# An eight-stage transformer kernel on eight cores: residual sums made on TensorE, first products by token halves, full attentions by half head groups

## Chip, cores and metric

One Trainium2 chip, all 8 cores, one launch. Each core computes one sequence of 512 tokens of width 128 with its own copy of all weights, and no core speaks to another. The metric is the device time of the slowest core in microseconds.

## Reference, cut to what matters

```python
x = _layernorm(x + _L0_attn_ref(x, ...))   # A0: causal attention, 16 heads of width 8, decay by distance
x = _layernorm(x + _L0_ffn_ref(x, ...))    # M0: GEGLU experts (12, top 2) and a shared one
x = _layernorm(x + _L1_attn_ref(x, ...))   # L1: linear attention
...                                        # F1: its GELU feed-forward, inside _L1_attn_ref
x = _layernorm(x + _L1_ffn_ref(x, ...))    # T1: ternary weights, LayerNorm inside
x = _layernorm(x + _L2_attn_ref(x, ...))   # A2: full cross-attention to given keys and values
x = _layernorm(x + _L2_ffn_ref(x, ...))    # M2: SiLU experts (8 and 4 that pass x, top 2)
x = _layernorm(x + _L3_attn_ref(x, ...))   # A3: full self-attention with LoRA terms on q and v
x = _layernorm(x + _L3_ffn_ref(x, ...))    # F3: sparse-spectrum product, as one 128x128 matrix
return x
```

Each attention is softmax(q k / sqrt(8)) v for 16 heads over 512 tokens. A0 is causal, A2 and A3 are full.

## The kernel before, in words

The program is nine stages, each a block in which the five engines run lists written out by hand and meet through semaphores: A0, M0, L1, F1, T1, A2, M2, A3, F3. The 512 tokens are four tiles (t = 0 to 3) of 128. Between two stages stands a `Seam`.

**Seam** (lines 163 to 314). DVE adds the stage's result in PSUM to the kept input in SBUF, tile by tile (`add`), takes statistics (`stats`, line 200), aggregates them by halves of two tiles (line 207), adds epsilon (`widen`, line 213). POOL raises that to the power -1/2 (line 247). DVE then normalizes into `G.xs` (line 239). PE transposes the two halves (`turn`, line 256): half 0 still in the old stage, half 1 in the new one, behind the block's barrier. ACT and DVE copy the transposed halves from PSUM (lines 278, 294), or split them into a high and a low part (280, 307). `entry.wait(pe)` then holds PE until both halves are there.

**Attention** (`attention_stage`, lines 492 to 936). The heads are four groups (NG) of four (GH). PE projects eight operands, one K and one Q for each group (line 685). ACT and DVE round them, and in A2 DVE builds each (`take_operand`, line 855) and copies the four keys of group 0 (`CAST`, line 864). Values are projected at line 706 and taken by DVE (lines 878, 884). A step is one head of one tile of 128 tokens, 64 in all (16 in a group), in the order of tiles and within one of heads:
- `rows(n)`, line 727: scores of 128 queries against 512 keys in one of three banks `psR`. DVE takes their maximum (`TENSOR_REDUCE`, line 895).
- `turn_max(g)`, line 741: after the 16 steps of a group PE transposes its maxima, and DVE adds them to the queries (`take_max`, line 901).
- `columns(n)`, line 756: transposed scores with the maximum in them, in one of three banks `psC`. ACT takes their exponentials (line 623).
- `weigh(k)`, line 772: after four exponentials PE multiplies by the values. After 16 steps ACT copies the sum (`copy_out`, line 610), PE turns it back (`turn_out`, line 785), and DVE divides (lines 907, 911).

PE issues `rows` `LEAD` = 20 steps ahead of `columns`:

```python
    LEAD = NT * GH + GH
    ...
                for n in range(HEADS):
                    ...
                    if n + LEAD < HEADS:
                        rows(n + LEAD)
                    if (n + LEAD) % (NT * GH) == 2 and g + 1 < NG:
                        turn_max(g + 1)
                    columns(n)
                    if hh == 2 and k:
                        weigh(k - 1)
```

At the end O is transposed (line 831) and, in A0 and A3, multiplied by Wo (line 838). In A3 ACT takes the high part of each projected operand (line 573) and PE subtracts the low rows (`lower`, line 700).

**Expert stages** M0 and M2 (`expert_stage`): three products of 128x512 (high and low parts, lines 158 to 160) make one hidden chunk. **F1** (`gelu_stage`) makes four such chunks, then the output (line 1825). **T1** (`ternary_stage`) also folds the LoRA weights of A3 (`fold_rank`, line 449; `mix` on DVE, lines 465 to 472; `scale_mixed` on ACT, lines 477 to 482). **F3** is one product per tile (line 2152) between POOL's sum of x and the bias (line 2141) and the last seam.

## Time and profile before

| what | value |
|---|---|
| median of 3 runs | 551.93 us (550.76 to 552.13) |
| the profiled execution's own time | 555.4 us |
| its span, core 3, the slowest | 553.9 us |
| spans of the eight cores | 543.4 to 553.9 us |
| PE busy | 462.3 us (83%) |
| DVE, ACT, POOL busy | 296.8, 236.1, 116.5 us |
| stages by their first normalization (us) | A0 to 98.9, M0 to 202.0, L1 to 288.2, F1 to 308.3, T1 to 326.5, A2 to 414.5, M2 to 454.5, A3 to 541.6, F3 to the end |

The page gives for each engine the time in which it worked, and for each group of instructions what ended the idle time before it. An average says little here: the stages have different limits. So the stages are read one at a time, in the timeline (instructions in order of time, each with the idle time before it and who ended it) and in windows (busy time of each engine in a stretch, with the clock granted to TensorE as a share of 2.4 GHz: 0.50 is 1.2 GHz).

### The profile page before, as it was taken

To read this page: it belongs to the slowest core of one execution; us is meant where nothing else is said; L and a number is where in the kernel's file an instruction comes from. 1 tells how busy PE (TensorE), PEld (TensorE's weight loads), DVE (VectorE), ACT (ScalarE), POOL (GpSimd) and SP (SyncE) were. 2 spreads that over 40 slices of the span, in tenths; PEclk is the share of its full clock that TensorE was granted. 3 is DMA by queue.
4 is the path that set the end of the run, shared out by engine and by line. 5 is a ranking of instruction groups with operands and counts; after the bars stand their busy time and mean duration, and the time that the engine had idled before them with its cause. 6 is when DMAs were issued, how large, how long until landed. Compare 5 with 4: busy or idle time off the path is not lost. (4 is left out here: it accounts for less than half of the span.)

```text
span 553.9 us, 9294 instructions; the slowest of 8 cores (543.4 to 553.9 us)
## 1 busy us (share of the span) xinstructions
PE 462.3 (83%) x2596; PEld 329.2 (59%) x2596; DVE 296.8 (54%) x742; ACT 236.1 (43%) x455; POOL 116.5 (21%) x136
## 2 busy tenths in 40 slices
PE   1999996699999949999967678899958969899952
PEld 0356654588888837999866553445416954545421
DVE  2255641354445464877435568988322454988314
ACT  0445563132232226555322436266732325466730
POOL 6162000443338012000010143800010014300002
PEclk9989998599999978999996789799975997899995
DMA  5200000413253202000005206000000000000000
GB/s 151 63 2 2 1 0 2 132 41 87 86 128 97 58 20 43 2 1 2 1 1 111 67 1 155 0 1 2 0 0 1 2 0 1 1 1 2 0 1 20
DMA packets 22130, 17.80 MB, mean 32 GB/s; under 512 B 5537, under 2 KB 18480, under 8 KB 22082
## 3 DMA queue, kind: packets, MB, share of 16 engines
q1 hardware_dynamic: 21218, 16.43, 11.5%
q10 hardware_dynamic: 864, 0.79, 0.5%
q8 instruction: 24, 0.39, 0.3%
q14 instruction: 24, 0.20, 0.1%
HBM read 16.94 MB, written 0.26 MB: 31 GB/s over the span
## 5 line engine op out<-in xcount | busy, mean ns | idle before, releaser
L895 DVE TENSOR_REDUCE A_negmax<-A_psR 128x1 fp32r<-128x512 f32 (+3 forms) x192 | 110.7, 618 | 32.3 <-PE A_psR L730 18.8
L623 ACT ACTIVATE A_PT<-A_psC 128x512 f32<-128x512 f32 (+3 forms) x192 | 95.6, 549 | 70.4 <-PE A_psC L756 44.8
L727 PE MATMUL A_psR<-g_Kone,A_Qop 128*128 128x512 f32 (+3 forms) x192 | 82.2, 446 | 7.5 <-DVE A_negmax L895 3.9
L247 POOL TENSOR_TENSOR g_rstd<-g_spread,g_minus_half 128x2 f32<-128x2 f32 (+1 forms) x18 | 13.3, 738 | 332.0 <-DVE g_spread L213 311.9
L756 PE MATMUL A_psC<-A_Qop,g_Kone 128*128 128x512 f32 (+3 forms) x192 | 76.6, 420 | 2.6 <-ACT A_PT L623 2.5
L727 PEld LDWEIGHTS A_psR<-g_Kone,A_Qop 128*128 128x128 f32 x192 | 38.7, 204 | 46.8 <-issue 44.0
L1166 ACT ACTIVATE M_gate<-M_psg,gated_weights_M_b 128x512 f32<-128x512 f32 x36 | 24.8, 690 | 61.6 <-PE M_psg L160 61.6
L1374 DVE SCALAR_TENSOR_TENSOR M_act<-M_psa,gated_weights_M_b,M_gate 128x512 f32<-128x512 f32 x36 | 27.0, 751 | 44.5 <-PE M_psY L1219 31.8
L756 PEld LDWEIGHTS A_psC<-A_Qop,g_Kone 128*128 128x128 f32 x192 | 37.9, 201 | 20.0 <-issue 17.0
L772 PE MATMUL g_psX<-A_PT,A_VA 128*32 128x512 f32 (+3 forms) x384 | 46.0, 550 | 2.6 <-ACT A_PT L623 2.2
L1219 PEld LDWEIGHTS M_psY<-gated_weights_M_W,M_act 128*128 128x128 f32 x288 | 38.7, 198 | 2.9
L1219 PE MATMUL M_psY<-gated_weights_M_W,M_act 128*128 128x128 f32 x288 | 38.8, 281 | 0.0
L256 PE MATMUL g_psX<-g_ident,g_xs 128*128 128x128 f32 x32 | 10.5, 413 | 33.4 <-DVE g_xs L239 24.5
L662 POOL CAST g_Kone<-A_Kop 32x512 fp32r<-32x512 f32 x36 | 23.8, 661 | 35.7 <-ACT A_Kop L587 24.1
L1338 DVE SCALAR_TENSOR_TENSOR g_X<-M_psY,M_w,g_X 128x128 f32<-128x128 f32 x80 | 22.7, 341 | 12.8 <-PE M_psY L1219 12.3
L256 PEld LDWEIGHTS g_psX<-g_ident,g_xs 128*128 128x128 f32 x32 | 5.1, 174 | 37.6 <-issue 36.9
L907 DVE RECIPROCAL A_rden<-g_psX 128x16 f32<-128x16 f32 x12 | 3.0, 252 | 42.2 <-PE g_psX L785 42.2
L1021 POOL TENSOR_TENSOR gated_weights_M_W_low<-gated_weights_M_raw,gated_weights_M_W_high 128x768 fp32r<-128x768 f32 x12 | 22.0, 1834 | 1.7
L1219 PEld LDWEIGHTS M_psY<-experts_weights_M_W,M_act 128*128 128x128 f32 x128 | 17.5, 205 | 1.2
L1721 DVE SCALAR_TENSOR_TENSOR L_Q<-L_ex,L_re 64x512 f32<-64x512 f32 x16 | 11.0, 685 | 13.4 <-ACT L_re L1649 13.1
L1018 POOL CAST gated_weights_M_W_high<-gated_weights_M_raw 128x768 fp32r<-128x768 f32 x12 | 9.9, 825 | 36.7 <-DMA gated_weights_M_raw<-L_ffn_We 36.7
L158 PE MATMUL M_psa<-g_xT_low,gated_weights_M_W_high 128*128 128x512 f32 x36 | 17.6, 489 | 0.0
(375 smaller groups left out, 906.1 us busy)
## 6 DMA issues: line engine op xcount, KB each, us to landing
gated_weights_M_raw<-L_ffn_We SPq DMA_DIRECT2D x12, 384.0 KB, 3.9
gated_weights_M_W<-L_ffn_We SPq DMA_DIRECT2D x12, 192.0 KB, 4.2
A_raw_weights<-L_ffn_w SPq DMA_DIRECT2D x2, 512.0 KB, 7.4
experts_weights_M_W<-L_ffn_w SPq DMA_DIRECT2D x8, 128.0 KB, 6.0
M_raw_weights<-L_attn_Wq SPq DMA_DIRECT2D x1, 512.0 KB, 7.3
M_raw_weights<-L_attn_Wk SPq DMA_DIRECT2D x1, 512.0 KB, 8.2
M_raw_weights<-L_attn_Wv SPq DMA_DIRECT2D x1, 512.0 KB, 3.6
eed_forward_weights_L_Wo<-L_attn_Wo SPq DMA_DIRECT2D x1, 512.0 KB, 5.2
```

The source lines that it names most:

```text
L158: pe.matmul(out, left[0], right[1], start=start, stop=False, skip_group_check=True)
L623: act.activation(PT[k % 2][:, hh, 0:N], psC[n % BANKS][:, 0:N], ACT.Exp).then_inc(exped, 1)
L662: pool.tensor_copy(Kone[g][block(hh), hh, :], Kop[g][block(hh), :]).then_inc(keys_by_pool, 1)
L727: mm = pe.matmul(out[:, 0:N], Qop[g][:, tokens(u)], Kone[g][:, hh, 0:N], start=True, stop=not causal, skip_group_check=True)
L756: mm = pe.matmul(out[:, 0:N], Kone[g][:, hh, tokens(u)], Qop[g][:, lo:T], start=True, stop=not causal, skip_group_check=True)
L772: mm = pe.matmul(psO[block(hh), lo:T], VA[:, u, GH * g + hh, :], PT[k % 2][:, hh, 0:T - lo], start=(u == 0), stop=(u == NT - 1), tile_posi ...
L895: dve.tensor_reduce(negmax[g % 2][:, u, BLOCK * hh:BLOCK * hh + 1], psR[n % BANKS][:, 0:N], AX.X, ALU.max, negate=True).then_inc(maxed, 1)
L1021: pool.tensor_tensor(low, raw, high.bitcast(F32), ALU.subtract).then_inc(self.cut_low, 1)
L1166: act.activation(gate[n % 2][:], psg[n % 2][:], ACT.Gelu, bias=bias)\
L1219: mm = pe.matmul(psY[x % 2][:, t, :], act_[n % RING][:, t * P:(t + 1) * P], weights.second(x)[:, c, :], start=(c == 0 and t == 0), stop=(c ...
L1338: return dve.scalar_tensor_tensor(out=acc[:, t, :], in0=psY[x % 2][:, t, :], scalar=w[:, t, e:e + 1], in1=acc[:, t, :], op0=ALU.mult, op1= ...
L1374: dve.scalar_tensor_tensor(out=act_[n % RING][:], in0=psa[n % 2][:], scalar=bias, in1=gate[n % 2][:], op0=ALU.add, op1=ALU.mult)\
```

## The change

- **Sums on TensorE.** In A0, F1, A2, A3 and F3, PE puts the kept x into the PSUM banks of the result by products with the identity (`residual`, two instructions for each of four tiles), and the stage's last products add to it. DVE's four `add` fall away; statistics and normalization read PSUM (`sums`). Two tiles are announced at a time (`complete`).
- **First products by halves.** M0 and M2 (first two outputs), F1 (first two chunks) and A3 (first two operands) multiply tokens 0 to 255 when their half is there, then the other 256. T1 waits for half 0 only before its first two products.
- **Full attentions by halves of each group.** In A2 and A3 a batch is 8 steps: two heads of four tiles. `turn_max` and `take_max` run after each batch, eight times and not four, into two new tiles `Qmax`. `LEAD` is 14 and the first 12 rows are issued ahead. The value projection and `take_values` come later, `weigh` is issued at steps 11, 14, 18, 21 of a group, DVE takes A2's operands at steps 2, 5, 20, 24, 36, 40. There are four `PT` tiles for two.
- In all three attentions the last columns (from step 54, in A0 from 48) use six banks.
- T1: `fold_rank` and `mix` come first, `cross.scale` goes from DVE to POOL, ACT loads its table before `scale_mixed`. F1: `scale_signs` comes before the last Fourier copy. The seam into A3 orders tokens tile by tile (`natural` gone), which makes its copies contiguous.

```diff
-    def vector(self, dve, add):
-        G, row = self.G, self.row
+    def vector(self, dve, add=None, sums=None):
...
+        if add:
+            add(0).then_inc(G.summed, 1)
+            add(1).then_inc(G.summed, 1)
...
+    def residual(self, pe, ps):
+        G = self.G
+        for t in range(NT):
+            pe.matmul(ps(t), G.ident[:], self.row[:, t, :], start=(t % 2 == 0), stop=False, skip_group_check=True)
+    def complete(self, t, mm):
+        if t % 2:
+            mm.then_inc(self.G.summed, 2)
...
+    def scalar(self, act, before=None):
         if self.table is not None:
             act.preload_act_table(self.table)
+        if before:
+            before(act)
...
+    def wait(self, engine, i=1):
+        engine.wait_ge(self.G.x_ready, self.entered + i + 1)
...
+        halved = not causal
+        BATCH = NT * GH // 2 if halved else NT * GH
+        batches = [BATCH * (b + 1) for b in range(HEADS // BATCH)]
+        LEAD = BATCH + (6 if halved else GH)
...
+        TAKEN = 4 if crossed else 2
+        high = [m.sb(f"high{i}", [P, T], F32R) for i in range(TAKEN)]
...
+        valued = psO if halved else psR[0]
...
+        def place(n):
+            g, i = divmod(n, NT * GH)
+            if halved:
+                half, i = divmod(i, BATCH)
+                return g, i // 2, 2 * half + i % 2
+            return g, i // GH, i % GH
...
+        LAST = 54 if halved else 48
+        def column_bank(n):
+            return (psC + psR)[(n - LAST) % (2 * BANKS)] if n >= LAST else psC[n % BANKS]
...
+        OPERANDS = (2, 5, 20, 24, 36, 40)
+        WEIGH = {NT * GH * g + n: NT * g + u for g in range(NG)
+                 for u, n in enumerate((11, 14, 18, 21) if g < NG - 1 else (11, 13))}
+        FIRST = BATCH + 4
+        def sums(t):
+            return psC[1 + t // 2][:, tokens(t % 2)]
...
+        def sums(t):
+            return psC[1 + t // 2][:, tokens(t % 2)]
...
+                def project_halves():
+                    for i in range(2):
+                        entry.wait(pe, i)
+                        cols = slice(2 * P * i, 2 * P * (i + 1))
+                        for n in range(2):
+                            g, s = tiles[n]
+                            mm = pe.matmul(bank(n)[:, cols], sides[s][0][:, g, :], xT[:, cols], start=(i == 0), stop=True,
+                                           skip_group_check=True)
+                            if i:
+                                mm.then_inc(projected, 1)
...
+                    if halved:
+                        pe.wait_ge(whole_ready if crossed else op_ready, 4)
...
+                if wts.mixed:
+                    project_halves()
...
+                    if (2 if wts.mixed else 0) <= n < NB:
...
+                    if halved and n == NB:
+                        turn_max(0)
...
+                    g, u, hh = place(n)
+                    target = min(n + LEAD + 1, FIRST + 2 * n if halved else HEADS)
+                    for i in range(done, min(target, HEADS)):
+                        rows(i)
+                        if i - 2 in batches[(0 if not halved else 1):-1] and i > LEAD:
+                            turn_max(batches.index(i - 2))
+                    done = max(done, target)
+                    if n + LEAD == HEADS + 2:
+                        turn_max(len(batches) - 1)
                     columns(n)
-                    if hh == 2 and k:
-                        weigh(k - 1)
-                    if u == 1 and hh == 3 and g:
+                    if halved and n in WEIGH:
+                        weigh(WEIGH[n])
+                    if not halved and hh == 2 and n > GH:
+                        weigh(g * NT + u - 1)
+                    if g and n % (NT * GH) == (9 if halved else 7):
                         turn_out(g - 1)
+                if halved:
+                    weigh(UNITS - 2)
                 weigh(UNITS - 1)
+                pe.wait_ge(x_kept, 1)
+                leave.residual(pe, sums)
                 turn_out(NG - 1)
                 pe.wait_ge(out_scaled, NG)
-                pe.wait_ge(exped, HEADS)
-                for t in range(NT):
-                    mm = pe.transpose(psC[0][:, tokens(t)], O[:, t, :], G.ident[:])
-                mm.then_inc(o_turned, 1)
-                if not crossed:
...
+                    for t in range(NT):
+                        leave.complete(t, pe.matmul(sums(t), O[:, t, :], G.ident[:], start=False, stop=True,
+                                                    skip_group_check=True))
...
+                            take_max(0)
+                        if n == 14:
+                            take_values()
+                        if n - 1 in batches[1:]:
+                            take_max(batches.index(n - 1))
...
+                leave.vector(dve, sums=sums)
...
+                    if n < (1 if gated else 2):
+                        if n:
+                            return
+                        outs = [(psa[0], 0), (psg[0], C_)] if gated else [(psa[0], 0), (psa[1], 1)]
+                        for i in range(2):
+                            entry.wait(pe, i)
+                            cols = slice(2 * P * i, 2 * P * (i + 1))
+                            for ps, c in outs:
+                                last = products(pe, ps[:, cols], [h[:, c * P:(c + 1) * P] for h in halves],
+                                                G.xT.cut((slice(None), cols)), True, True)
+                                if i and not gated:
+                                    last.then_inc(hidden.sem, 1)
+                        if gated:
+                            last.then_inc(hidden.sem, 1)
...
+                    if c == 2:
+                        base_ready.wait(pe)
+                        leave.residual(pe, sums)
...
+                lora.fold_rank(pe, psF)
                 pe.wait_ge(wts.prepared, 9)
-                entry.wait(pe)
+                entry.wait(pe, 0)
                 hidden_of(0)
                 hidden_of(1)
+                entry.wait(pe)
...
+                leave.scalar(act, lambda act: lora.scale_mixed(act, psF))
...
+                cross.scale(pool)
...
-                cross.scale(dve)
+                lora.mix(dve, psF)
...
+                kept.wait(pe)
+                leave.residual(pe, sums)
                 entry.wait(pe)
                 for t in range(NT):
-                    mm = pe.matmul(psY[:, t, :], G.whole[:, t * P:(t + 1) * P], wts.M[:], start=True, stop=True)
-                mm.then_inc(projected.sem, 1)
+                    leave.complete(t, pe.matmul(sums(t), G.whole[:, t * P:(t + 1) * P], wts.M[:], start=False, stop=True,
...
-            seams.append(Seam(G, 7, G.X, natural=True, table=ACT.Exp))
+            seams.append(Seam(G, 7, G.X, table=ACT.Exp))
```

The order on PE shows three places. (A semaphore can stand under the name of an earlier stage that used the same number.)

PE in A2, from the last early rows to the first `columns`, before:

```order
L685 MATMUL A_psC<-g_xT_whole,middle_weights_cross_Wq 128x512 [waits A2_whole_ready]
L727 MATMUL A_psR<-g_Kone,A_Qop 128x512 [waits A2_maxed] x6
L727 MATMUL A_psR<-g_Kone,A_Qop 128x512 [waits A2_op_ready,A2_maxed]
L727 MATMUL A_psR<-g_Kone,A_Qop 128x512 [waits A2_maxed]
L727 MATMUL A_psR<-g_Kone,A_Qop 128x512 [waits A2_op_ready,A2_keys_by_pool,A2_maxed]
L741 MATMUL g_psX<-g_ident_r,A_negmax 128x128 [waits A2_maxed]
L741 MATMUL g_psX<-g_ident_r,A_negmax 128x128 x3
L727 MATMUL A_psR<-g_Kone,A_Qop 128x512 [waits A2_maxed] x4
L756 MATMUL A_psC<-A_Qop,g_Kone 128x512 [waits A2_max_in]
L727 MATMUL A_psR<-g_Kone,A_Qop 128x512 [waits A2_maxed]
L756 MATMUL A_psC<-A_Qop,g_Kone 128x512
```

and now (L807 is `rows`, L828 `turn_max`, L783 the values, L846 `columns`):

```order
L807 MATMUL A_psR<-g_Kone,A_Qop 128x512 [waits A2_keys_by_vector,A2_maxed]
L807 MATMUL A_psR<-g_Kone,A_Qop 128x512 [waits A2_maxed]
L828 MATMUL g_psX<-g_ident_r,A_negmax 128x128 [waits A2_maxed,A2_whole_ready]
L828 MATMUL g_psX<-g_ident_r,A_negmax 128x128 x3
L783 MATMUL g_psX<-middle_weights_cross_Wv,middle_weights_cross_vT 128x128 [waits A2_whole_ready]
L783 MATMUL g_psX<-middle_weights_cross_Wv,middle_weights_cross_vT 128x128 x3
L807 MATMUL A_psR<-g_Kone,A_Qop 128x512 [waits A2_maxed] x2
L846 MATMUL A_psC<-A_Qmax,g_Kone 128x512 [waits A2_max_in,A2_whole_ready]
L807 MATMUL A_psR<-g_Kone,A_Qop 128x512 [waits A2_maxed] x2
L846 MATMUL A_psC<-A_Qmax,g_Kone 128x512 [waits A2_whole_ready]
```

`turn_max` now follows ten rows, and the first `columns` twelve; before they followed 17 and 21.

PE at the end of A2, before:

```order
L756 MATMUL A_psC<-A_Qop,g_Kone 128x512 [waits A2_exped]
L772 MATMUL g_psX<-A_PT,A_VA 32x512 [waits A2_exped]
L772 MATMUL g_psX<-A_PT,A_VA 32x512 x3
L785 MATMUL g_psX<-g_ident,A_Osb 128x128 [waits A0_o_copied,A2_max_in,A0_inverted]
L785 MATMUL g_psX<-g_ident,A_Osb 128x128 x3
L831 MATMUL A_psC<-g_ident,A_O 128x128 [waits A0_inverted,A2_exped]
L831 MATMUL A_psC<-g_ident,A_O 128x128 x3
```

and now (L865 is `weigh`, L251 `residual`, L878 `turn_out`, L942 the sum):

```order
L865 MATMUL g_psX<-A_PT,A_VA 32x512 [waits A2_exped]
L865 MATMUL g_psX<-A_PT,A_VA 32x512 x3
L865 MATMUL g_psX<-A_PT,A_VA 32x512 [waits A2_exped]
L865 MATMUL g_psX<-A_PT,A_VA 32x512 x3
L251 MATMUL A_psC<-g_X,g_ident 128x128 [waits A2_x_kept]
L251 MATMUL A_psC<-g_X,g_ident 128x128 x3
L878 MATMUL g_psX<-g_ident,A_Osb 128x128 [waits A2_out_copied,A2_max_in,A0_out_scaled]
L878 MATMUL g_psX<-g_ident,A_Osb 128x128 x3
L942 MATMUL A_psC<-g_ident,A_O 128x128 [waits A0_out_scaled]
L942 MATMUL A_psC<-g_ident,A_O 128x128 x3
```

The identity products stand between the last weighing and `turn_out`.

PE in F3, before:

```order
L542 UNCONDITIONAL_BRANCH
L2145 UNCONDITIONAL_BRANCH [waits barrier_Pool_Activation_PE_DVE_SP_release]
L256 MATMUL g_psX<-g_ident,g_xs 128x128 [waits g_normed] x2
L2152 MATMUL F_psY<-late_weights_F_M,g_xT_whole 128x128 [waits g_F3_kept,g_x_ready]
L2152 MATMUL F_psY<-late_weights_F_M,g_xT_whole 128x128 x3
```

and now (L272 is `turn`, L251 `residual`, L2300 the product):

```order
L2291 UNCONDITIONAL_BRANCH [waits barrier_Pool_Activation_PE_DVE_SP_release]
L272 MATMUL g_psX<-g_ident,g_xs 128x128 [waits g_normed] x2
L251 MATMUL F_psY<-g_X,g_ident 128x128 [waits g_F3_kept,L1_numbered]
L251 MATMUL F_psY<-g_X,g_ident 128x128 x3
L2300 MATMUL F_psY<-late_weights_F_M,g_xT_whole 128x128 [waits g_x_ready]
L2300 MATMUL F_psY<-late_weights_F_M,g_xT_whole 128x128 x3
```

The identity products stand ahead of the products with x.

## Rows read from the trace of the kernel before

**Rows 1.** Windows of core 3; after the microseconds each engine's busy us, granted clock, DMA.
```profile
361.40:387.40 26.00, 25.98 (x141) 13.76 (x140) 21.72 (x36) 17.85 (x34) 0.00 (x0) 1.00 0.01 2
480.40:486.50 6.10, 6.10 (x24) 3.81 (x23) 5.19 (x9) 3.97 (x7) 0.00 (x0) 0.72 0.00 0
```

**Rows 2.** Timeline of core 3, PE and DVE in the column phase (start, us, what, [idle before <-releaser]).
```profile
361.64 2.48 DVE L895 TENSOR_REDUCE A_negmax<-A_psR 128x1 fp32r<-128x512 f32 x4 [0.58 <-PE A_psR L727]
...
371.25 0.39 PE L727 MATMUL A_psR<-g_Kone,A_Qop 128*128 128x512 f32 x1
371.48 0.40 PE L756 MATMUL A_psC<-A_Qop,g_Kone 128*128 128x512 f32 x1
...
372.85 1.06 PE L772 MATMUL g_psX<-A_PT,A_VA 128*32 128x512 f32 x8
...
392.09 0.63 PE L741 MATMUL g_psX<-g_ident_r,A_negmax 128*128 128x128 f32 x4 [0.35 <-DVE A_negmax L895]
```

**Rows 3.** Timeline, start of stage A2.
```profile
335.50 0.85 DVE L864 CAST g_Kone<-A_Kop 32x512 fp32r<-32x512 f32 x2
...
338.75 0.70 PE L727 MATMUL A_psR<-g_Kone,A_Qop 128*128 128x512 f32 x2 [1.81 <-DVE A_VA L878]
...
339.71 1.28 DVE L895 TENSOR_REDUCE A_negmax<-A_psR 128x1 fp32r<-128x512 f32 x2
...
356.01 0.63 PE L756 MATMUL A_psC<-A_Qop,g_Kone 128*128 128x512 f32 x1
```

**Rows 4.** Timeline, end of stage A2.
```profile
406.41 1.07 PE L772 MATMUL g_psX<-A_PT,A_VA 128*32 128x512 f32 x8 [0.84 <-ACT A_PT L623]
...
408.60 0.84 PE L785 MATMUL g_psX<-g_ident,A_Osb 128*128 128x128 f32 x4 [1.13 <-ACT A_Osb L610]
...
410.45 1.09 PE L831 MATMUL A_psC<-g_ident,A_O 128*128 128x128 f32 x4 [1.01 <-DVE A_O L911]
...
413.37 0.48 DVE L200 BATCH_NORM_STATS2 g_stats<-g_X 128x6 f32<-128x128 f32 x2
...
414.51 0.60 DVE L239 TENSOR_SCALAR g_xs<-g_X,g_mv,g_rstd 128x128 f32<-128x128 f32 x2
```

**Rows 5.** Timeline, stage A3: fifth pair of row products, last weighing.
```profile
472.35 0.63 PE L727 MATMUL A_psR<-g_Kone,A_Qop 128*128 128x512 f32 x2
...
531.75 1.06 PE L772 MATMUL g_psX<-A_PT,A_VA 128*32 128x512 f32 x8 [0.84 <-ACT A_PT L623]
```

**Rows 6.** Timeline, end of stage A0.
```profile
93.52 2.05 PE L838 MATMUL A_psC<-early_weights_decay_Wo,A_oT 128*128 128x128 f32 x8 [0.95 <-ACT A_oT L628]
...
98.89 0.60 DVE L239 TENSOR_SCALAR g_xs<-g_X,g_mv,g_rstd 128x128 f32<-128x128 f32 x2
```

**Rows 7.** Timeline, first and sixth product of stage M2.
```profile
418.67 0.76 PE L158 MATMUL M_psa<-g_xT_low,experts_weights_M_W_high 128*128 128x512 f32 x1 [1.36 <-DVE g_xT_low L307]
...
420.94 0.63 PE L160 MATMUL M_psa<-g_xT_high,experts_weights_M_W_low 128*128 128x512 f32 x1
```

**Rows 8.** Timeline, stage T1 and its seam.
```profile
320.12 0.69 DVE L465 SCALAR_TENSOR_TENSOR late_weights_lora_mix_q<-T_psF,e_weights_lora_same_head 128x512 f32<-128x512 f32 x1 [0.26 <-PE T_psF L449]
...
326.98 0.70 PE L256 MATMUL g_psX<-g_ident,g_xs 128*128 128x128 f32 x2 [1.38 <-DVE g_xs L239]
...
328.28 0.62 ACT L278 ACTIVATE g_xT_whole<-g_psX 128x256 f32<-128x256 f32 x1
```

**Rows 9.** Timeline, end of stage F1.
```profile
303.77 1.06 PE L1825 MATMUL F_psY<-feed_forward_weights_F_W,F_act 128*128 128x128 f32 x8
...
308.31 0.60 DVE L239 TENSOR_SCALAR g_xs<-g_X,g_mv,g_rstd 128x128 f32<-128x128 f32 x2
```

**Rows 10.** Timeline and, for line 2152, the chain of waits, stage F3.
```profile
543.55 1.26 POOL L2141 TENSOR_TENSOR g_X<-g_xs,late_weights_F_bias 128x512 f32<-128x512 f32 x1 [1.07 <-ACTq L2128]
...
545.05 2.06 PE F_psY L2152 x8
...
550.13 0.60 DVE L239 TENSOR_SCALAR g_xs<-g_X,g_mv,g_rstd 128x128 f32<-128x128 f32 x2
```

284 lines of the change are left out of this document (154 added, 130 removed).

## Prediction

> **What bounds the kernel now.** I first read the windows by stage, then in each stage that the change touches the timeline, asking at each wait which one ends last. In the attentions three stretches differ. In the middle of A2 PE is busy 25.98 of 26.00 us at the full 2.4 GHz while DVE has 21.7 of work [rows 1]: PE paces it, at 32 steps in 26.0 us or 0.81 a step. The parts agree: a row and a column product follow each other by 0.23, a weighing for four steps takes 1.06 [rows 2], so 0.46 + 0.27, and the rest is turning. At the start DVE paces: rows wait for a free bank, hence for maxima, one each 0.62 us (2.48 for four, [rows 2]), and the first column product comes only at 356.01, 17.3 us after the first row product [rows 3]. At the end no row is left for the last twenty columns and PE waits for exponentials (0.84 before the last weighing, [rows 4]). Between stages nothing overlaps: the seam's full length is on the path.
>
> **A2, working from the trace's own times.**
>
> Start. The first row product waited 1.81 us for the values [rows 3]. These and two of the four key copies move behind it (0.43 each, from 0.85 for two), but the second operand must still be made, so I take 1.6 and the first maximum at 338.1, not 339.7. Then DVE does nine maxima (5.6), two operands and one taking of maxima (some 0.7 each, since they handle 512 columns like a maximum; 2.1) and two copies (0.9): 8.6. The first column stands at 346.7, 9.3 earlier.
>
> Steps 0 to 10. Their rows are issued two at a time at first, and DVE paces: 14 maxima (8.7), one taking (0.7), the values (1.1) and two operands (1.4), 12.0 us in all, to 358.7. PE has 25 products of 0.23 and two turnings there, half of that time.
>
> Steps 11 to 49. PE paces at 0.81 a step and one more turning for 16 steps, 0.47 (0.63 for the four, less the overlap of the last, [rows 2]): 0.84. 39 steps are 32.8, to 391.5. DVE has 29.7 of work here, so it is covered, but by 3 us only.
>
> Steps 50 to 63. PE has 14 columns (3.2), four weighings (4.2), a turning and a turning out (1.1): 8.5, and 0.9 until the last exponential is done. ACT needs half a microsecond for each, 7.0, and is covered. The last weighing starts at 400.9 instead of 406.41 [rows 4]: **-5.5**.
>
> **A3.** The first two operands start on the first half of x. Of the wait about 1.1 us is won, and 0.2 by contiguous copies: 1.3. The fifth pair of rows goes at 471.05, not 472.35 [rows 5]. Two maxima, turning and taking follow, and the first column stands at 473.8. Eleven steps at DVE's pace, without operands, are 10.0; then 32.8 and 9.4 as in A2: 526.0 against 531.75 [rows 5]: **-5.7**. Where DVE was hidden so far it now has four more takings (2.8 us) in each stage; they cost nothing while PE paces, and all 2.8 if it doesn't.
>
> **Ends of stages.** Second-half statistics start at 413.37 and normalization at 414.51 [rows 4], so 1.14 us per half in order, 2.28 for two without the adds. Now the first half is announced when two of four tiles are done. In A2 that is 411.0 (410.45 and half of 1.09), with 0.1 for the semaphore; normalization at 413.4 is **-1.1**. A3 has the same form: **-1.1**. In A0 the product runs at half clock, 2.05 for what takes 1.06 elsewhere [rows 6, 9]; its first half is done at 94.55, normalization at 96.95, not 98.89: **-1.9**. The eight identity products are 1.06 us. They lie in PE's wait of 1.13 for ACT's copy [rows 4]: nothing. If that copy came sooner they would cost up to 1.1 each.
>
> In F1 they aren't hidden: PE has products back to back. Output ends at 303.77 + 1.06 + 1.06 = 305.9, its first half at 305.4, normalization at 307.8, not 308.31 [rows 9]: **-0.5**.
>
> In F3 the identity products wait for POOL's sum, done at 544.81, and x is ready at 545.05 [rows 10]. So they push the product by their full length, at the slow clock 2.05 (eight of the same shape took 2.06). First half at 545.05 + 2.06 + 1.03 + 0.1 = 548.2, normalization at 550.5, not 550.13: **+0.4**. Between a warm 1.06 and the 2.06 this is -0.6 to +0.4; the clock was low there, so I take the upper.
>
> **Normalizing out of PSUM.** Two now take 0.60 us from SBUF [rows 4], and I leave them there. The Trainium skill (VectorE: DVE Perf Modes, Why PSUM operands drop a tier) speaks against the change: an fp32 operation with one source runs doubled from SBUF and never from PSUM. By its clock of 0.96 GHz that is an estimated 0.07 us for each normalization, 1.3 us for four in five seams, and the sum would be 534 us. No row here has the same form on both sides.
>
> **First products elsewhere.** M2's first product waits 1.36 us for the second half, and six products last to 421.4, 2.7 us at half clock [rows 7]. Half of that, 1.3, fits in the wait: **-1.3**. M0 has six such products and the same seam: **-1.3**. The bound is 0 where PE isn't the limit later.
>
> **T1 and its seam.** ACT's copy at 328.28 came right behind its table load, though the transposes had ended at 327.7 [rows 8]: -0.5. On DVE the mixing, 1.9 us for four operations from 320.12 on (0.69 for the first, [rows 8]), goes ahead of the statistics. That gives up to 0.9, but `fold_rank` now stands before the first product, about 2.5 us at the slow clock against 1.1 of wait. I take **-1.0** for all, between -1.5 and 0. POOL's `cross.scale` lies in idle time.
>
> More banks for the last columns of A0: taken at nothing.
>
> **Sum.** -5.5 - 5.7 - 1.1 - 1.1 - 1.9 - 0.5 + 0.4 - 1.3 - 1.3 - 1.0 = -19.0. The profiled execution took 555.4, 3.5 above the median, so it would become 536.4 and the median 551.9 - 19.0 = **533 us**. A measurement of this kernel can tell about 0.3% (1.7 us) from no change.
>
> **Rivals.**
>
> *DVE paces the column phase too.* For it: DVE loses 0.58 us at each weighing [rows 2] and has 3 us of room only. With ten such losses, steps 11 to 49 are 35.5 us in A2 and 34.0 in A3: +2.7 and +1.2, 537 us. Against it: the losses are PE's time, in which DVE waits because PE paces.
>
> *The half-first gains don't come,* since copies of the second half and the barrier end last whatever PE did before. Without M0, M2 and T1 and half of the ends: 3.6 + 2.8, 539.5 us. Against it: in M2 nothing but the x of the second half ended the wait [rows 7].
>
> *Columns start no earlier.* The first three wait for operands 6 to 8, whose banks they use. If these came as late as the old start the bodies would give only their shorter end, some 3 us each: 538.5 us. Against it: their order is ahead of all batches on PE.
>
> *The clock: slower.* In 480.4 to 486.5 the granted clock was 0.72 though PE was busy throughout [rows 1]; it had waited for DVE's maxima before. Such waits now lie in steps 0 to 10. At 1.2 GHz a step costs PE 1.6 and not 0.84 us. From 25 steps of the 128 on (19.0 / 0.76) the gain is gone; with 40 at that clock it is 564 us. The Trainium skill (TensorE: Matmul & The Clock Gate, A second HAM failure mode: psum-queue depth-cycling) tells of a kernel that waited briefly between groups and went to and fro between both clocks. Against it: the middles of the stages ran at 1.00 with a wait at each weighing, and the low stretch of 6 us was in the old start as well.
>
> **How the numbers follow.** Forecast 0.70, DVE 0.10, half-first 0.09, columns 0.06, clock 0.05. The likeliest case by itself runs from all bounds at their good end (bodies -8 each where steps 0 to 10 keep PE's pace, T1 -1.5, F3 -0.6, and one more us in A0's end if the identity products leave PE warm: 526) to bodies of -3.5 each (537). The three middle rivals lie at 537 to 540; with a pair of their mechanisms together it is 542. I leave out the clock and take 525 to 542. Faster by over 0.3% takes all cases but the clock and a rest: 0.94; within 0.3%: 0.02; slower: 0.04.
>
> **What would show it.** Right: first column 9 us after the first row in A2; in its middle PE busy throughout, 0.84 a step; some 10 us from the last maximum to the last weighing; from the sum's first half to normalization 2.3 us; in F3 eight identity products between POOL's sum and the first product; six products of 256 columns ahead of the second half in M0 and M2. Wrong: gaps of PE over 0.2 us in steps 11 to 49 ended by DVE, a granted clock under 0.8 there, PE's wait for ACT after `residual` gone, or a seam of the old length.

## The result, and the profile after

The changed kernel takes **534.18 us** (median, 532.51 to 535.27), the kernel before 551.52 on the same chip: a ratio of 0.968, with a 95% interval of 0.965 to 0.972. It was timed once more on another chip, beside three of the experiments: 534.65 against 551.13, 0.970 (0.968 to 0.973). The forecast was 533.

The profiled execution has its slowest core, core 1, at 533.7 us. Four experiments (`tail`, `sums_fill`, `fill_seam`, `u_t1`) ran on a chip whose cores 0 to 3 were disturbed; what is said of these four is read from cores 4 to 7, and no ratio of theirs is used.

Where the time went is easiest to see stage by stage. A stage runs here from the first normalization at one seam to the first at the next, on DVE's timeline. A0 with its loads, 90 to 99 us, differs between cores by several us whatever the kernel; the other stages repeat to about 0.1 us on cores that go through the same clock. Medians of the cores:

| us | A0 | M0 | L1 | F1 | T1 | A2 | M2 | A3 | F3 |
|---|---|---|---|---|---|---|---|---|---|
| before | 96.6 | 101.5 | 86.7 | 20.0 | 17.8 | 87.9 | 39.0 | 87.2 | 8.6 |
| changed | 93.8 | 98.9 | 87.4 | 19.3 | 17.5 | 83.5 | 34.4 | 81.6 | 9.0 |
| difference | -2.8 | -2.6 | +0.7 | -0.7 | -0.2 | -4.4 | -4.5 | -5.6 | +0.4 |

They add up to -19.7 where the sum of the terms was -19.0; the medians of the timed runs, which go by the slowest core, differ by 17.3. L1 has no term; before, it ran from 86.1 to 87.5 by core. Part of M0's -2.6 belongs to the profile of before, in which cores 0 to 3 took 103 us; on cores 4 to 7 it went from 99.6 to 98.9, by -0.7. A2 gave 3 us less than forecast (with T1 4.6, not 7.6), and M2 gave 3.2 more.

**The middle of the columns.** Windows of core 1: columns 12 to 43 of A2, the same of A3, A2's tail from column 44 to the last weighing, and of that the part from column 50 on. The figures of a line are in the order of [rows 1]: length, then PE, PE's weight loads, DVE, ACT and POOL busy, granted clock, DMA.

```profile
353.16:380.73 27.57, 27.41 (x154) 14.99 (x154) 24.67 (x42) 18.31 (x34) 9.85 (x10) 1.00 0.01 1
470.10:497.24 27.14, 27.14 (x155) 14.92 (x154) 23.56 (x40) 18.16 (x34) 0.00 (x0) 1.00 0.00 1
380.73:395.77 15.04, 14.19 (x84) 5.94 (x83) 5.61 (x10) 11.05 (x21) 0.00 (x0) 1.00 0.00 1
384.60:395.77 11.17, 10.31 (x64) 3.90 (x63) 2.17 (x5) 8.73 (x17) 0.00 (x0) 1.00 0.01 1
```

PE is busy throughout (in A2 but for 0.16 us) and at 1.00, as in [rows 1]: 32 steps take 27.14 in A3, 0.848 each, where I had 0.84. DVE has 23.6 of work in it, so it is still covered. A2's 27.57 is 0.4 longer; DVE makes the last operands there. From column 50 on PE is busy for 10.3 of 11.2 us.

**A2's start.** Timeline of core 1, PE and DVE.

```profile
329.04 0.70 PE L807 MATMUL A_psR<-g_Kone,A_Qop 128*128 128x512 f32 x2
329.62 1.29 DVE L1013 TENSOR_REDUCE A_negmax<-A_psR 128x1 fp32r<-128x512 f32 x2 [0.83 <-PE A_psR L807]
...
336.39 1.09 PE L807 MATMUL A_psR<-g_Kone,A_Qop 128*128 128x512 f32 x2 [0.87 <-DVE g_Kone L976]
337.71 0.63 PE L828 MATMUL g_psX<-g_ident_r,A_negmax 128*128 128x128 f32 x4 [0.23 <-DVE A_negmax L1013]
338.18 1.57 PE L783 MATMUL g_psX<-middle_weights_cross_Wv,middle_weights_cross_vT 128*128 128x128 f32 x8
338.45 0.69 DVE L1023 TENSOR_TENSOR A_Qmax<-g_psX,A_Qop 128x512 fp32r<-128x512 f32 x1 [0.39 <-PE g_psX L828]
...
340.29 1.29 DVE L1013 TENSOR_REDUCE A_negmax<-A_psR 128x1 fp32r<-128x512 f32 x2 [0.55 <-PE A_psR L807]
340.41 0.63 PE L846 MATMUL A_psC<-A_Qmax,g_Kone 128*128 128x512 f32 x1
```

The first column stands 11.4 us behind the first row here and 10.6 on five other cores, where it was 17.3 before [rows 3]; I had worked with 9.6. Two things are missing in that. From the first maximum (329.62) to the end of the taking (338.45 + 0.69) DVE needs 9.5 us where I had 8.6: it waits 0.39 for the turned maxima, and its maxima and operands take a little longer than I gave them. (Its wait of 0.83 lies ahead of the first maximum, that of 0.55 behind the taking, and DVE has work while PE waits 0.87 for the third key copy.) Then PE still has the value products (338.18) and two rows ahead of the first column: 1.3 us here, 0.45 on core 3. The rest of what parts the cores is the granted clock. Windows around the first column, core 1 and core 3:

```profile
338.00:342.00 4.00, 4.00 (x18) 3.36 (x17) 3.06 (x6) 0.60 (x1) 0.00 (x0) 0.58 0.00 0
333.00:337.00 4.00, 3.74 (x20) 2.54 (x20) 3.61 (x7) 1.04 (x2) 0.00 (x0) 1.00 0.00 0
```

On cores 1, 6 and 7 the clock is low there for 3.4 us, and A2 takes 83.8 us instead of 83.4 to 83.5.

**A2's end.** Timelines of core 1, PE, ACT and DVE, to be laid beside [rows 4].

```profile
391.30 1.06 PE L865 MATMUL g_psX<-A_PT,A_VA 128*32 128x512 f32 x8 [0.76 <-ACT A_PT L684]
392.89 1.09 ACT L684 ACTIVATE A_PT<-A_psC 128x512 f32<-128x512 f32 x2 [0.75 <-PE A_psC L846]
394.54 0.60 ACT L684 ACTIVATE A_PT<-A_psC 128x512 f32<-128x512 f32 x1 [0.56 <-PE A_psC L846]
...
396.76 1.16 PE L251 MATMUL A_psC<-g_X,g_ident 128*128 128x128 f32 x8
397.96 0.63 PE L878 MATMUL g_psX<-g_ident,A_Osb 128*128 128x128 f32 x4
399.50 1.13 PE L942 MATMUL A_psC<-g_ident,A_O 128*128 128x128 f32 x8 [0.91 <-DVE A_O L1033]
400.38 0.49 DVE L202 BATCH_NORM_STATS2 g_stats<-A_psC 128x6 f32<-128x128 f32 x2 [1.03 <-PE A_psC L942]
...
402.77 0.73 DVE L244 TENSOR_SCALAR g_xs<-A_psC,g_mv,g_rstd 128x128 f32<-128x128 f32 x2
```

Three things are to be read here. PE waits for an exponential (0.76), and ACT then twice for a column (0.75, 0.56): the two take turns (the tail). The identity products (L251) fill exactly the wait of 1.13 that stood ahead of the turning out in [rows 4], so they cost nothing, as forecast. And the last product has 8 records of 1.13 us in all, where the transposes that it replaces had 4 (1.09 in [rows 4]). The normalization starts 2.39 behind the first statistics and takes 0.73 for two tiles, not 0.60.

**M2.** Timeline of core 1: the first and the last of its twelve products of 256 columns, and the first router product.

```profile
405.52 0.55 PE L158 MATMUL M_psa<-g_xT_low,experts_weights_M_W_high 128*128 128x256 f32 x1
...
408.05 0.41 PE L160 MATMUL M_psa<-g_xT_high,experts_weights_M_W_low 128*128 128x256 f32 x1
408.26 0.21 PE L158 MATMUL g_psX<-experts_weights_M_Wr_low,g_xT_high 128*128 128x12 f32 x1
```

And its windows: A2's end, the seam, M2's first stretch.

```profile
394.00:402.00 8.00, 5.58 (x40) 2.94 (x38) 1.85 (x9) 2.97 (x4) 0.27 (x1) 1.00 0.00 0
402.00:404.00 2.00, 0.66 (x2) 0.32 (x2) 1.42 (x7) 0.00 (x0) 1.13 (x2) 0.88 0.00 0
404.00:412.00 8.00, 7.06 (x30) 6.62 (x30) 2.04 (x11) 1.97 (x4) 0.69 (x2) 0.50 0.00 0
412.00:414.00 2.00, 2.00 (x6) 1.51 (x6) 0.81 (x10) 0.92 (x2) 0.00 (x0) 0.56 0.00 0
414.00:422.00 8.00, 8.00 (x57) 7.33 (x56) 4.66 (x20) 3.37 (x7) 0.00 (x0) 1.00 0.01 3
```

The products of the first half start while the second is still being turned. From the normalization to the first router product it is 5.49 us, where it was 6.86 (414.51 [rows 4] to 421.37). That is the forecast's -1.3. The rest is the granted clock. It is at its lower level from 403.5 to 413.7, until 8.2 us behind M2's first product; on core 3 before, it came back at 429.4, 10.7 us behind that product. Which cores are compared matters: before, M2 took 35.9 and 36.0 us on cores 5 and 6, where the clock came back 7.7 us behind the normalization, and 38.8 to 40.0 on the others, where it took 12.3 to 15.2. Against the former M2 gained 1.6 us, not 4.5.

**F3.** Timeline of core 1, beside [rows 10].

```profile
524.39 2.05 PE L251 MATMUL F_psY<-g_X,g_ident 128*128 128x128 f32 x8 [0.59 <-POOL g_X L2287]
526.23 1.91 PE L2300 MATMUL F_psY<-late_weights_F_M,g_xT_whole 128*128 128x128 f32 x8
```

The identity products wait for POOL's sum and stand ahead of the product by their full length at 1.2 GHz.

### The profile page after: what moved, and what is told of

Read it like the earlier page. It is cut to its first block and busy times, and to the rows that moved or that the text cites. A ratio compares the mean times of both kernels' runs of the same rounds, so it can differ in the third digit from the quotient of the medians.

```text
span 533.7 us, 9525 instructions; the slowest of 8 cores (526.0 to 533.7 us)
## 1 busy us (share of the span) xinstructions
PE 459.9 (86%) x2694; PEld 332.4 (62%) x2694; DVE 300.6 (56%) x727; ACT 237.0 (44%) x455; POOL 118.2 (22%) x139
## 3 DMA queue, kind: packets, MB, share of 16 engines
q1 hardware_dynamic: 21218, 16.43, 10.9%
## 5 line engine op out<-in xcount | busy, mean ns | idle before, releaser
L684 ACT ACTIVATE A_PT<-A_psC 128x512 f32<-128x512 f32 (+3 forms) x177 | 89.2, 549 | 59.6 <-PE A_psC L846 38.2
L807 PE MATMUL A_psR<-g_Kone,A_Qop 128*128 128x512 f32 (+3 forms) x192 | 79.1, 429 | 6.4 <-DVE A_negmax L1013 3.8
L807 PEld LDWEIGHTS A_psR<-g_Kone,A_Qop 128*128 128x128 f32 x192 | 36.9, 194 | 45.3 <-issue 43.3
L865 PE MATMUL g_psX<-A_PT,A_VA 128*32 128x512 f32 (+3 forms) x384 | 46.0, 551 | 2.8 <-ACT A_PT L684 2.0
L846 PE MATMUL A_psC<-A_Qmax,g_Kone 128*128 128x512 f32 x120 | 48.0, 412 | 0.0
L1358 PEld LDWEIGHTS M_psY<-gated_weights_M_W,M_act 128*128 128x128 f32 x288 | 37.2, 191 | 2.9
L272 PE MATMUL g_psX<-g_ident,g_xs 128*128 128x128 f32 x32 | 9.9, 369 | 31.0 <-DVE g_xs L244 22.5
L724 POOL CAST g_Kone<-A_Kop 32x512 fp32r<-32x512 f32 x36 | 22.4, 623 | 60.5 <-DVE A_Kop L969 32.1
L846 PEld LDWEIGHTS A_psC<-A_Qmax,g_Kone 128*128 128x128 f32 x120 | 22.4, 191 | 9.6 <-issue 7.3
L272 PEld LDWEIGHTS g_psX<-g_ident,g_xs 128*128 128x128 f32 x32 | 4.8, 160 | 35.1 <-issue 34.6
L846 PE MATMUL A_psC<-A_Qop,g_Kone 128*128 128x512 f32 (+3 forms) x57 | 21.6, 391 | 0.0
L865 PEld LDWEIGHTS g_psX<-A_PT,A_VA 128*32 128x32 f32 x384 | 7.8, 107 | 16.3 <-issue 15.5
L1716 PE MATMUL L_psN<-L_VA,L_AT 128*128 128x65 f32 x128 | 17.1, 266 | 0.6 <-ACT L_S L1806 0.6
```

What stands on the lines that cost most here:

```text
L684: act.activation(PT[k % PTS][:, hh, 0:N], column_bank(n)[:, 0:N], ACT.Exp).then_inc(exped, 1)
L724: pool.tensor_copy(Kone[g][block(hh), hh, :], Kop[g][block(hh), :]).then_inc(keys_by_pool, 1)
L807: mm = pe.matmul(out[:, 0:N], Qop[g][:, tokens(u)], Kone[g][:, hh, 0:N], start=True, stop=not causal, skip_group_check=True)
L846: mm = pe.matmul(out[:, 0:N], Kone[g][:, hh, tokens(u)], queries(n)[:, lo:T], start=True, stop=not causal, skip_group_check=True)
L865: mm = pe.matmul(psO[block(hh), lo:T], VA[:, u, GH * g + hh, :], PT[k % PTS][:, hh, 0:T - lo], start=(u == 0), stop=(u == NT - 1), tile_po ...
L1358: mm = pe.matmul(psY[x % 2][:, t, :], act_[n % RING][:, t * P:(t + 1) * P], weights.second(x)[:, c, :], start=(c == 0 and t == 0), stop=(c ...
```

## The experiments

Each is the changed kernel with one thing altered. None leaves out any part of the computation.

**1. The old attention order** (`halved` off, old operand and key order, two buffers instead of four).

```diff
-        halved = not causal
+        halved = False
-        TAKEN = 4 if crossed else 2
+        TAKEN = 2
-        OPERANDS = (2, 5, 20, 24, 36, 40)
+        OPERANDS = (2, 5, 20, 24, 36, 40) if halved else (0, 2, 4, 6, 8, 10)
```

> The changed kernel with A2 and A3 in the old order again (batches of a whole head group, 20 rows of lead, old order of operands, keys and values, two probability buffers); sums, first products, T1 and A0's banks stay changed. My terms for the two bodies were -5.5 and -5.7; the traces of before and after, which differ in A2 by -4.5 and in A3 by -5.6 with ends of -1.1 each, leave -3.4 to -4.5 for the halves of each. If the halves make the difference, A2 and A3 get 3.5 to 5.7 us longer each, and the kernel takes 534 + 8 to 11 = 542 to 545 us. If instead something else of the change (half-first projections in A3, sums) shortened them, it stays under 539. If the late clock matters, M2 stays at 34.4 us all the same.

Measured: 540.3 us, ratio 0.982 (0.974 to 0.990), less than the 542 to 545 expected. A2 86.5 (+3.0), A3 84.8 (+3.3), M2 34.5, every other stage within 0.2. So at the median core the halves are worth 3.0 and 3.3 us, below the 3.5 to 5.7 expected of each, and M2's short time does not come from A2.

Part of it is the clock. On cores 5 and 7 A3 took only 83.05 (+1.5). Windows of steps 0 to 10 of A3 in this run, core 1 and core 5:

```profile
463.71:473.55 9.84, 9.84 (x40) 5.93 (x38) 7.72 (x12) 6.26 (x11) 0.00 (x0) 0.74 0.01 2
459.97:468.28 8.31, 8.31 (x39) 3.85 (x38) 7.41 (x13) 6.23 (x11) 0.00 (x0) 1.00 0.01 3
```

PE is busy throughout in both, and the same steps take 1.5 us more where the clock is low, as it was in the old start in [rows 1]. No core of the changed kernel has a low stretch there in A3. So of A3's 3.3 us about 1.5 is work and 1.8 is clock. In A2 all eight cores of this run have a low stretch around the first column, so its 3.0 can't be parted.

**2. All sums on DVE again.**

```diff
-                leave.residual(pe, sums)
...
-                leave.vector(dve, sums=sums)
+                dve.wait_ge(x_kept, 1)
+                dve.wait_ge(output_made, 1)
+                leave.vector(dve, lambda t: dve.tensor_tensor(G.X[:, t, :], sums(t), G.X[:, t, :], ALU.add))
```

> The changed kernel with every sum with x on the vector engine again (A0, F1, A2, A3, F3), nothing else. By my terms (A2 -1.1, A3 -1.1, A0 -1.9, F1 -0.5, F3 +0.4, normalizing out of PSUM +0.07 each): A0 +1.9, A2 and A3 +1.1 each, F1 +0.5, F3 -0.4, together +4.2 less up to 1.3, 537 to 538.5 us. Rival: identity products cost PE time that isn't covered and the sums gain nothing; then 533 to 535 us, and A2 and A3 stay within 0.3. The traces of before and after say for A0 -2.8 in all.

Measured: 537.7 us, ratio 0.976 (0.968 to 0.984), as long as expected but otherwise made up. A3 +1.7; A2 only +0.3; F1 +0 between cores of like clock (20.40 on both); F3 -0.44; M0 -0.7 on the six cores whose clock came back 1.5 us or more sooner behind that seam, and nothing on the other two (98.9); A0, from the start of ACT's last copy of the sums to the normalization, +1.95 (9.64 against 7.69). A3's product with the output weights had lost the clock (core 4, timeline):

```profile
511.93 0.63 PE L944 MATMUL A_psC<-g_ident,A_O 128*128 128x128 f32 x4 [0.90 <-DVE A_O L1031]
513.51 2.05 PE L950 MATMUL A_psC<-late_weights_lora_Wo,A_oT 128*128 128x128 f32 x8 [0.94 <-ACT A_oT L690]
```

**3. The sums on DVE, but PE as busy as with them.** Four identity products, which nobody reads, at the place of the real ones.

```diff
-                leave.residual(pe, sums)
+                for _ in range(NT):
+                    pe.matmul(psR[0][:, 0:P], G.ident[:], G.ident[:], start=True, stop=True)
                 turn_out(NG - 1)
```

> The attentions' sums on the vector engine (as in the run with all sums there), with four identity products of the same form as those of the sums (eight records) at the same place ahead of the last turning out, written to a bank that nobody reads; F1 and F3 stay as changed. With the sums on the vector engine A3 got 1.7 us longer and its product with the output weights ran at 2.05 instead of 1.13; A0 from the last copy to the normalization 1.95, A2 0.3. If half of what the sums gain in A3 and A0 is that the identity products keep PE's clock up for the product behind them, A3 is 82.3 to 82.5 and A0's end 9.3 or less (the product back at 1.13 to 1.9), and A2 stays at 83.8. If the gain is the missing additions alone, A3 stays at 83.3 and A0's end at 9.6.

Measured: A3 82.1 to 82.4, A0's end 8.27, A2 83.75 on cores 4 and 5. Core 4, timeline of A3's end:

```profile
512.04 1.16 PE L936 MATMUL A_psR<-g_ident 128*128 128x128 f32 x8
513.24 0.63 PE L878 MATMUL g_psX<-g_ident,A_Osb 128*128 128x128 f32 x4
514.78 0.63 PE L946 MATMUL A_psC<-g_ident,A_O 128*128 128x128 f32 x4 [0.91 <-DVE A_O L1033]
516.38 1.13 PE L952 MATMUL A_psC<-late_weights_lora_Wo,A_oT 128*128 128x128 f32 x8 [0.97 <-ACT A_oT L690]
```

The output product is back at 1.13. So of the 1.7 us that the sums gain in A3 against experiment 2 about 0.9 is clock, and of the 1.95 in A0's end 1.4. The additions taken off DVE are worth 0.6 in A0 and 0.8 in A3.

**4. First products of M0 and M2 on the whole x.**

```diff
-                    if n < (1 if gated else 2):
+                    if False:
...
+                entry.wait(pe)
                 for n in range(NCH + LAG):
```

> The changed kernel with the first products of M0 and M2 (and only these) waiting for the whole x again. M2 got 4.5 us shorter and M0 2.6 by the change, where I had 1.3 each. Theory A, the work only: each gets 1.3 to 1.4 longer, 537 us, and M2 is 35.8. Theory B: what PE does at once in the first half is what brings its clock up sooner; M2 gets 3 to 4.5 longer, with the granted clock at its upper level some 2 us later, M0 2 to 2.6, and the kernel takes 539 to 541 us. Theory C: M2's shorter time came from A2 (which ends at another clock); then M2 gets 1.3 longer as in A, though the kernel with the old A2 shows a long M2.

Measured: 540.0 us, ratio 0.980 (0.969 to 0.991). M2 38.4 (+4.0), M0 99.6 (+0.7, less than either theory gave it). Windows of core 5 from 4 us ahead of the normalization (405.03):

```profile
401.00:405.00 4.00, 1.13 (x8) 0.97 (x8) 2.24 (x12) 0.17 (x1) 0.71 (x1) 0.91 0.00 0
405.00:409.00 4.00, 1.43 (x4) 0.67 (x4) 2.33 (x7) 0.77 (x2) 1.38 (x3) 0.50 0.00 0
409.00:413.00 4.00, 3.69 (x12) 3.14 (x12) 0.00 (x0) 1.20 (x2) 0.00 (x0) 0.50 0.00 0
413.00:417.00 4.00, 4.00 (x14) 3.52 (x14) 1.50 (x15) 0.60 (x1) 0.00 (x0) 0.50 0.00 0
417.00:421.00 4.00, 4.00 (x25) 3.51 (x25) 1.19 (x9) 1.89 (x4) 0.00 (x0) 0.88 0.02 4
```

The clock is low for 13.7 us on every core, not 7 (or 10 on cores 1, 6 and 7 of the changed kernel). For M2 theory B holds: by the work alone it would be 1.5 of the 4.0 (6.98 us from the normalization to the first router product, against 5.49), and what is left, 2.5, goes with the longer low stretch.

**5. Fill at one seam.** PE multiplies the identity by itself in the two waits of the seam behind A2.

```diff
+                if tag in ("A2",):
+                    for _ in range(8):
+                        pe.matmul(psR[0][:, 0:P], G.ident[:], G.ident[:], start=True, stop=True)
                 leave.tensor(pe)
+                if tag in ("A2",):
+                    for _ in range(3):
+                        pe.matmul(psR[0][:, 0:P], G.ident[:], G.ident[:], start=True, stop=True)
```

> The changed kernel with products of the identity by itself in PE's waits at the seam from A2 to M2, whose result nobody reads: 8 (2.2 us at the full clock) in the wait of 2.70 for the first normalization, 3 in the wait of 0.94 for the second. In the changed kernel the granted clock is 0.50 from 1.3 us after the normalization until 8 us after M2's first product, and M2 takes 34.4 us. If this low stretch is what is left of M2's loss by the clock, and idle time sets it off, M2 takes 31 to 32.5 us, a later normalization by up to 0.5 included. If the clock goes down whatever PE does there, M2 stays at 34.4, or 35 to 36 where the fill itself runs at the low clock and delays the turning.

Measured: the granted clock stays at 1.00 from A2 into M2 (core 4; the normalization is at 402.38), so idle time does set the fall off:

```profile
398.00:402.00 4.00, 3.09 (x26) 2.75 (x24) 2.05 (x10) 0.51 (x1) 0.66 (x1) 1.00 0.00 0
402.00:406.00 4.00, 2.55 (x17) 1.98 (x16) 2.47 (x9) 0.77 (x2) 1.43 (x4) 1.00 0.00 0
406.00:410.00 4.00, 3.85 (x26) 3.48 (x26) 1.17 (x13) 1.68 (x3) 0.00 (x0) 1.00 0.02 4
```

But M2 is 33.33, only 1.1 below the 34.4 of the cores with 7 us of low clock, less than the 2 to 3.4 expected. On those cores the low stretch ends 6.1 us behind the normalization and M2's first product starts at 2.75, so at most half of 3.3 us was to be had, less PE's wait for the second half of x. It was the low stretch of 10 us (M2 36.7) and of 13 (38.1) that had more to give. A3 behind it was 82.4, 0.8 longer: 0.25 ahead of its first row product, and 0.5 at its end, where the clock now fell 3.9 us ahead of the normalization (0.9 in the changed kernel, core 4), so that the product with the output weights took 2.04 us and not 1.13. Fill at one seam moved the low stretch at another.

**6. T1 in its old order.**

```diff
-                lora.fold_rank(pe, psF)
-
                 pe.wait_ge(wts.prepared, 9)
-                entry.wait(pe, 0)
+                entry.wait(pe)
...
-                leave.scalar(act, lambda act: lora.scale_mixed(act, psF))
+                lora.scale_mixed(act, psF)
+                leave.scalar(act)
```

> The changed kernel with T1 in the old order: the rank products ahead of the second output product, mixing behind the aggregates, the scale of the cross weights on the vector engine, the table load ahead of the four weight copies, hidden products behind the whole x. I had -1.0 us (-1.5 to 0) for T1 and its seam, and the traces show T1 0.2 shorter and the time from the normalization to A2's first projection 0.5 shorter. So T1 18.1 to 18.3 at the median and A2 84.0, 0.7 us in all; if the new order gained nothing, both stay within 0.1 for cores of like clock.

Measured: T1 itself the same on cores of like clock (18.4 against 18.46), A2 84.2 to 85.1 where it was 83.45. Of these 0.8 to 1.6 us, 0.5 is the seam (4.49 from the normalization to the first projection, against 4.00), as costed from [rows 8]; the rest lies between the first row and the first column, 10.9 to 12.0 us instead of 10.6. On core 6 (10.9) the clock is at 1.00 there; on cores 4, 5 and 7 (11.5, 11.5, 12.0) it is low for 3.4 us around the first column, so part of their excess is clock. Where the 0.3 of core 6 come from stays open.

**7. A3's first projections on the whole x.**

```diff
                 if wts.mixed:
-                    project_halves()
+                    entry.wait(pe)
                 for n in range(NB + 2):
-                    if (2 if wts.mixed else 0) <= n < NB:
+                    if n < NB:
```

> The changed kernel with A3's first two projections waiting for the whole x. I had 1.3 us for them (1.1 of the wait, 0.2 by contiguous copies, which stay). A3 got 5.6 us shorter by the change, of which undoing the halves took 3.3 and undoing the sums 1.7. So 0.6 is left: A3 82.1 to 82.2. By my own term it is 82.6 or more.

Measured: 535.9 us, ratio 0.973 (0.969 to 0.977), and A3 82.7, +1.15, the 1.1 of the prediction's own term and not the rest of 0.6. The pieces of A3 undone one by one (3.3, 1.7, 1.15) make 6.1 where the whole is 5.6. Two of them move the clock. Without that they are 1.5, 0.8 and 1.15, 3.4 us in all, where cores 0 to 2 of the kernel before, whose clock was not low at the first columns of A3 either, took 4.6 more than the changed kernel. The 1.2 us between are in none of the pieces; the order of tokens at the seam and the six banks were not undone by themselves.

**8. The tail.** The first two weighings of the last group later.

```diff
-                 for u, n in enumerate((11, 14, 18, 21) if g < NG - 1 else (11, 13))}
+                 for u, n in enumerate((11, 14, 18, 21) if g < NG - 1 else (13, 15))}
```

> The changed kernel with the weighings of the first two steps of the last head group, in A2 and A3, set behind the columns 61 and 63 and not 59 and 61. From column 50 to the last weighing the changed kernel takes 10.6 us where I had 9.4; PE stands 0.75 us for an exponential at the first of these weighings while columns 60 and 61 could run, and the scalar engine then waits twice, 0.75 and 0.57, for columns. If that order is what my term for the tail lacked, each body gets 1.0 to 1.2 us shorter, A2 82.4 and A3 80.5, the kernel 2.0 to 2.4 faster. If PE's own work bounds the tail, nothing moves, or it gets up to 1 us longer each, since four weighings now stand behind the last column.

Measured: A2 82.3 on cores 6 and 7 (-1.15), A3 80.6 (-0.9). From column 50 to the last weighing it is 10.1 us where it was 11.2 (the 10.6 of the expectation is counted from column 51), so 1.1 us of the tail hung on that order. But M2 was 38.15 there, 3.7 longer, and 34.0 on core 5: the low stretch was 13.7 us on cores 6 and 7 and 3.4 on core 5.

**9. F3 in halves.** Identity products and products of the first two tiles, then those of the last two.

```diff
-                leave.residual(pe, sums)
-                entry.wait(pe)
+                for i in range(2):
+                    for t in leave.tiles(i):
+                        pe.matmul(sums(t), G.ident[:], leave.row[:, t, :], start=(t % 2 == 0), stop=False,
+                                  skip_group_check=True)
+                    entry.wait(pe)
```

> The changed kernel with F3's identity products parted: those of the first two tiles, their products with M, then those of the last two and theirs. In the changed kernel all eight records of identity products stand ahead of the first product, at half clock 2.05 us. If they are on the path by their full length, the first half of the sum comes 1.03 us sooner and F3 takes 8.0 us, not 9.0; the kernel gains 1.0. If the seam is bound by its second half, F3 stays at 8.9 to 9.0 and the kernel within 0.2 us.

Measured: 534.9 us, ratio 0.970 (0.961 to 0.979), and F3 8.60, -0.39, between the 8.0 and the 9.0 expected. The first half is summed at about 520.2 and ready early, but on DVE its normalization stands behind the statistics of the second half, which now wait (core 0, timeline):

```profile
520.88 1.06 PE L2303 MATMUL F_psY<-late_weights_F_M,g_xT_whole 128*128 128x128 f32 x4
522.14 0.50 DVE L202 BATCH_NORM_STATS2 g_stats<-F_psY 128x6 f32<-128x128 f32 x2 [0.49 <-PE F_psY L2303]
...
523.29 0.41 DVE L244 TENSOR_SCALAR g_xs<-F_psY,g_mv,g_rstd 128x128 f32<-128x128 f32 x1
```

**10 to 12. The changed kernel again, and two combinations.** `tail_f3` is experiment 8 with F3's sum on DVE; `tail_f3_fill` has the fill of experiment 5 behind A0, A2 and A3 as well.

> The changed kernel as it is, on the chip on which the next three run, so that they have a like to stand against: 533 to 535 us where the kernel before takes 550 to 552, ratio 0.965 to 0.972, and the stages at 83.4 (A2), 34.3 to 36.8 (M2) and 81.5 (A3) us.

> The changed kernel with the later weighings of the last group (A2 and A3 1.15 and 0.9 shorter where they ran alone) and with F3's sum on the vector engine (0.44 shorter). The work alone gives -2.5 us against the changed kernel on the same chip. Rival: the length of M2 hangs on the instant at which the clock falls at the seam ahead of it; where the later weighings ran alone, M2 was 34.0 on one undisturbed core and 37.0 to 38.2 on the other three. By that M2 is 3.7 us longer on most cores, and the kernel is 1 us slower than the changed one.

> As the one before, and the identity by itself as fill in PE's waits at the seams behind A0, A2 and A3 (8 and 3 products each, as at A2's seam alone, where the granted clock then stayed at 1.00 and M2 took 33.3). If fill holds the clock wherever the wait is, M2 is 33.3 whatever the instant, M0's first stretch is at the full clock too and M0 1 to 2 us shorter, F3's product takes 1.1 and not 2.0 (F3 7.6 to 8.0): 5 to 7 us faster than the changed kernel, 527 to 529. A3 was 0.8 longer behind the fill at A2's seam, so it may be less by as much. If fill delays the turning or the clock falls all the same, it is no faster than the one before.

| | us | ratio to before (95%) | M0 | A2 | M2 | A3 | F3 |
|---|---|---|---|---|---|---|---|
| changed again | 534.65 | 0.970 (0.968 to 0.973) | 98.8 | 83.4 | 34.3 | 81.6 | 9.0 |
| tail and F3 | 532.89 | 0.967 (0.965 to 0.970) | 99.0 | 82.3 | 38.0 | 80.6 | 8.7 |
| the same with fill | 527.10 | 0.957 (0.955 to 0.960) | 97.1 | 82.4 | 33.3 | 80.8 | 7.6 |

The second can't be told apart from the changed kernel, as the intervals overlap: against 2.4 us of shorter stages stand 3.7 more in M2, as its rival said (that it would be 1 us slower did not show). The third is **7.5 us faster than the changed kernel**, its interval clear of it. The second differs from it by the fill alone, which is therefore worth 5.8 us. M2 now agrees between the cores: it is 33.31 to 33.34 on all eight. Its windows on core 0, from 4 us ahead of the normalization behind A2:

```profile
395.00:399.00 4.00, 3.09 (x27) 2.81 (x25) 1.96 (x9) 0.61 (x1) 0.56 (x1) 1.00 0.00 0
399.00:403.00 4.00, 2.55 (x18) 1.97 (x16) 2.46 (x9) 0.77 (x2) 1.53 (x4) 1.00 0.00 0
403.00:407.00 4.00, 3.84 (x27) 3.42 (x26) 1.17 (x12) 1.65 (x3) 0.00 (x0) 1.00 0.01 4
```

## Why the prediction was right, and where its steps missed

The time and the sign were right. Several terms were not, and the total met its mark because they missed to both sides: that it came so close is luck.

| term | forecast | measured |
|---|---|---|
| A2, normalization to first column (with T1's seam) | -9.8 | -8.1 to -8.6 |
| A2, first column to last weighing | 54.2 us | 55.4 us |
| A2, end | -1.1 | -0.3 (experiment 2) |
| A3, normalization to first column | -6.6 | -6.9 |
| A3, first column to last weighing | 52.2 us | 53.8 us |
| A3, end | -1.1 | -1.2 |
| A0, end | -1.9 | -2.3 |
| F1 | -0.5 | 0 (experiment 2) |
| F3 | +0.4 | +0.4 |
| M0, first products | -1.3 | -0.7 (experiment 4) |
| M2, first products | -1.3 | -1.4 work, stage -4.5 |
| T1 and its seam | -1.0 | seam -0.5, A2's start -0.3 to -1.4 more, part of it clock |

**The bodies.** The mechanism was right: columns start 7 to 9 us sooner, PE paces the middle, and part of what is won at the start is given back behind it (5.0 us in A2, 2.4 to 3.3 in A3), since the last columns no longer run by themselves. Steps 0 to 10 took 9.6 us in A3 and 10.7 to 10.8 in A2 (forecast 10.0 and 12.0) and steps 11 to 49 took 33.1 and 33.5 (32.8).

The tail, from column 50 to the last weighing, is the term that failed in both bodies: I gave PE's work, 8.5, and 0.9 for the last exponential, 9.4, and it is 11.2. I counted four weighings of 1.06 us in it, and there are five (on core 1 at 385.01, 387.35, 391.30, 392.95 and 394.61, ahead of the last at 395.77); with the fifth and 0.7 that I can't assign PE is busy for 10.3. "ACT needs half a microsecond for each and is covered" was wrong too: PE waited 0.76 for ACT and then ACT for PE, and that wait takes the place of the 0.9 that I had put ahead of the last weighing. Experiment 8 took 1.1 us out of the tail by the order alone.

The other miss is A2's start, where I summed DVE's work without its waits and left out PE's value products ahead of the first column. The halves by themselves are worth 3.0 and 3.3 at the median core (experiment 1), of which 1.8 in A3 is a clock that I had counted as a danger and not as a gain.

**A2's end.** I read the transposes of [rows 4] at 1.09 us for four records and took the first half as done behind half of that. Those 1.09 were at the lower clock: on core 0 of the kernel before they took 0.63. And the identity product that replaces a transpose has twice its records, 1.13 us at the full clock. So the first half comes 0.25 later than by transposes at that clock, and little is left: 0.3 by experiment 2. Core 1 after against core 3 before gives the 1.1 of the forecast, but only because core 3 had the low clock there.

**A0's and A3's ends** came out near their terms. In A0 it was for another reason than I gave: I counted the additions and left the product at half clock. The additions are 0.6 of it, and 1.4 is PE's clock, which the identity products hold up for the product behind them (2.05 us before [rows 6], 1.13 now; experiment 3). "They cost nothing" was an understatement there. In A3 the term holds by the work: in the kernel before the same product already took 1.13 us on cores 3 to 7, and from the start of ACT's last copy to the normalization it went from 8.59 to 7.43. The 0.9 us of clock in experiment 2 belong to that variant, whose clock fell earlier.

**F1.** The products are back to back, as forecast, and what DVE saves PE pays: nothing is left. **F3** is right in mechanism and size: the eight products at half clock are on the path.

**M0 and M2.** In M2 the work was sized rightly (5.49 against 6.86 us); in M0 it is half of the forecast. What I left out is the low stretch of PE's clock behind the seam: 7 to 10 us in the changed kernel's first profile, 13.7 on all cores without the early products, none with fill. The early products do not secure the short one: it was 13.7 us as well on one core of the changed kernel's second profile (M2 38.0 there), on two of experiment 8 and on six of experiment 11. So 1.4 of M2's 4.5 us are work; the rest depends on where the low stretch fell, and that it fell well in the changed kernel is luck. The Trainium skill (TensorE: Matmul & The Clock Gate, Why this matters for your kernels) advises to leave TensorE no long gap between bursts of products, or its clock goes down; the traces of experiments 4 and 5 agree. I had looked at the clock only as a way to lose, in the rival.

**Normalizing out of PSUM.** Two tiles take 0.73 us against 0.60 from SBUF, 0.065 more for each normalization. Over two tiles in five seams that costs 0.13 each time, which the sum left out. By the Trainium skill (VectorE: DVE Perf Modes, Why PSUM operands drop a tier) the estimate was 0.07 for each, and the trace agrees.

**The rivals.** DVE did not pace the middle (23.6 of 27.1 us). The half-first gains came (experiments 4 and 7), though less in M0; in that rival's price the half of the ends (1.1, 1.1, 1.9, 0.5) is 2.3, not 2.8. The columns did start early. In the middle of the columns the clock stayed at 1.00 in both stages. At the first columns it did fall for 3.4 us in A2 on cores 1, 6 and 7 and cost 0.3 to 0.4 there, far from the 25 slow steps at which the gain would be gone. In the old order it fell longer: 6.8 us around A2's first column on every core before, and 3.4 to 6.8 in A3 on five. So at the starts of both attentions as at the seams the clock helped the change.

## What to carry to other kernels

Where one engine's clock follows its work, cost an edit at a seam twice: by the work on the path, and by how long the engine then stands idle ahead of a busy stretch. Here a few products whose result nobody reads, in the waits of three seams, were worth 5.8 us, more than most edits, and made M2 alike on all cores. When an edit's effect is read, compare cores of like clock: the median of the cores gave the halves 3.3 us in A3 where the work gave 1.5. And read a duration at the clock at which it will run, and of the same form: the transposes of four tiles took 4 records here and the identity products in their place 8.

## What the runs showed of the hardware that was not expected

- The low stretch of the granted clock at the seam of A2 came in lengths of about 3, 7, 10 and 14 us on cores of otherwise like work, and M2 followed with 34.0, 34.3, 36.7 and 38.1 us. Which one a core got changed with shifts of a microsecond in A2 (experiments 8 and 11).
- In the old order of the attentions the clock also fell around the first columns of A2 and A3; the same eleven steps of A3 took 9.84 us with it and 8.31 without (experiment 1).
- With products in the waits of the seams PE's clock did not fall at all behind A2, and behind A0 only on cores 2 and 4, for 3.4 us. F3, whose products then ran at the full clock, took 7.56 us on all cores against 8.68 with the same code and no fill.
- Two kernels with the same work in a stage differ there by up to 4 us: M2's code is the same in the changed kernel (34.3 on most cores) and in experiment 8 (38.15 on two).
